# The dense layer of a four-block transformer: two sequences a turn, 512-column products, weights split once

### What does this kernel compute?

```python
x = x + _L0_attn_ref(_layernorm(x), ...)          # 16 heads of 16
x = x + _L0_ffn_ref(_layernorm(x), ...)           # 64 experts, top 8

# _L1_attn_ref, per sequence, on _layernorm(x)
q, k, v = split(silu(x @ w_qkv.T))                # 16 heads, 128 each
out = causal_decay(q @ k.T) @ v                   # exp(-s * (i - j)) for j <= i
out = norm_w * out * rsqrt(mean(out ** 2) + 1e-6)
x = x + (sigmoid(x @ w_gate.T) * out) @ w_out.T

# _L1_ffn_ref, on _layernorm(x)
x = x + (silu(x @ w_gate.T) * (x @ w_up.T)) @ w_down.T
```

### What does the change do?

Layer 1 runs in four turns of two sequences. Query, key, gate and the feed-forward's first products have 512 columns, one PSUM bank each, where they had 256. Each weight unit is read from DRAM unsplit and split once, in the first turn (the feed-forward's in the second); both halves are stored in DRAM, and later turns load the pair back into a ring of five units of 1 MB. The last two heads' output weights, which were multiplied unsplit in fp32, are split as the rest. W1 is gone, as is its loading during the experts; the loops over turns are written out. A turn needs the expert rows of two sequences, so before layer 1 and in each turn there are 32 gathers where there were 16. In the first turn the second sequence's rows are combined while the first one's values are computed.

```diff
-OUT_SPLIT = H1 - 2
+NP = NB // 2
+PS = 2 * SEQ
+PT = 2 * TB
 RING = 4
...
+SLOTS = 5
+PART = DC * 512
...
+        rows = sb("rows", [P, TB * RING, D])
+        ring = sb("ring", [P, SLOTS, 2, PART], F32R)
+        raw = sb("raw", [P, 2, PART])
...
+        UNITS = []
+        for _t in range(NP + 1):
+            UNITS += [(_t, "V", i) for i in range(VG)] if _t < NP else []
+            UNITS += [(_t, "F", i) for i in range(HJ)] if _t > 0 else []
+            UNITS += [(_t, "H", i) for i in range(H1)] + [(_t, "O", 0)] if _t < NP else [(_t, "H", i) for i in range(2)]
+        PLACE = {u: n for n, u in enumerate(UNITS)}
+        SPLITS = [n for n, (t, kind, i) in enumerate(UNITS) if t == (1 if kind == "F" else 0)]
...
+            def load_raw(m):
+
+                if m >= 2:
+                    sp.wait_ge(S["d_wlo"], m - 1)
+                at = 0
+                for start, n in raw_pieces(*UNITS[SPLITS[m]][1:]):
+                    sp.dma_start(raw[:, m % 2, at:at + n], w1[:, start:start + n]).then_inc(raw_loaded[m % 2], 16)
+                    at += n
+
+            def store_unit(m):
+
+                n = SPLITS[m]
+                kind, i = UNITS[n][1:]
+                sp.wait_ge(S["d_wlo"], m + 1)
+                sp.dma_start(wsplit[stored_place(kind, i)][:, :, 0:unit_words(kind, i)],
+                             ring[:, n % SLOTS, :, 0:unit_words(kind, i)].bitcast(F32)
+                             ).then_inc(unit_moved[n % SLOTS], 16)
+
+            def load_unit(n):
+
+                kind, i = UNITS[n][1:]
+                slot_free(sp, n)
+                source = SPLITS[[UNITS[k][1:] for k in SPLITS].index((kind, i))]
+                sp.wait_ge(unit_moved[source % SLOTS], moved_count(source))
+                sp.dma_start(ring[:, n % SLOTS, :, 0:unit_words(kind, i)].bitcast(F32),
+                             wsplit[stored_place(kind, i)][:, :, 0:unit_words(kind, i)]
+                             ).then_inc(unit_moved[n % SLOTS], 16)
...
+            for n in range(len(UNITS)):
+                m = split_number(n)
+                if m is None:
+                    load_unit(n)
+                else:
+                    store_unit(m)
+                    if m + 2 < len(SPLITS):
+                        load_raw(m + 2)
...
             def gather_first(k):
                 top_expert = E - TOPK + k
                 pool.wait_ge(b_stored[0], 16 * (top_expert // 2 + 1))
                 pool.wait_ge(b_stored[1], 16 * ((top_expert + 1) // 2))
+                pool.sem_inc(S["pool_carrier"], 1)
                 gather_rows(0, k)
+                gather_rows(1, k)
 
...
+                        for n in (2 * h, 2 * h + 1):
+                            gather_rows(2 * b + 2 + n // TOPK, n % TOPK)
...
+            def three_passes(o, unit, step, at, hi, lo):
+
+                high_ready(unit)
+                for c in range(DC):
+                    for x_ in (hi, lo):
+                        pe.matmul(o, high(unit)[:, c * step + at:c * step + at + P], x_[:, c, :],
+                                  start=(c == 0 and x_ is hi), stop=False)
+                low_ready(unit)
+                for c in range(DC):
+                    ins = pe.matmul(o, low(unit)[:, c * step + at:c * step + at + P], hi[:, c, :],
+                                    start=False, stop=(c == DC - 1))
                 return ins
 
...
+                unit, at = (PLACE[b, "H", h + 2], HW) if h + 2 < H1 else (PLACE[b, "O", 0], (h + 2 - H1) * D)
+                high_ready(unit)
+                low_ready(unit)
+                for t in range(PT):
+                    for k, (g, W) in enumerate(((ghi, high(unit)), (ghi, low(unit)), (glo, high(unit)))):
...
+                        d_scores(b, h, 0)
                         if h + 1 < H1:
-                            d_project(b, h + 1)
+                            d_query(b, h + 1)
+                        elif ahead:
+                            d_trans3(b + 1, 1)
+                        d_scores(b, h, 1)
+                        if h + 1 < H1:
+                            d_key(b, h + 1)
+                            d_gates(b, h + 1)
...
+            def high_part(n):
+
+                m = split_number(n)
+                kind, i = UNITS[n][1:]
+                act.wait_ge(raw_loaded[m % 2], raw_count(m))
+                slot_free(act, n)
...
+                    words = unit_words(kind, i)
+                    ins = nc.scalar.activation(high(n)[:, 0:words], src[:, 0:words], ACT.Copy)
+                ins.then_inc(S["d_whi"], 1)
...
+                for t in range(PT):
+                    ins = nc.vector.scalar_tensor_tensor(out=x3[:, t, :],
+                                                         in0=bank[6 + t // 2][:, t % 2 * D:(t % 2 + 1) * D],
+                                                         scalar=rstdp[:, t:t + 1], in1=X[:, b * PT + t, :],
...
+                    if b == 0 and 1 <= j < 4:
+                        high_part(PLACE[1, "F", j + 4])
...
+            for i in range(VG):
+                high_part(PLACE[0, "V", i])
...
+            nc.vector.tensor_scalar(nrmh[:], nrm[:], 0.5, None, ALU.mult).then_inc(S["nrm_halved"], 1)
+            for i in range(2):
+                low_split(PLACE[0, "V", i])
             d_combine(0, TOPK - 1)
+            d_stats3(0)
             d_norm3(0)
-            d_low3(0)
-            dve.wait_ge(S["norm_loaded"], 16)
-            for h in range(H1):
-                ins = nc.vector.tensor_scalar(out_weights(h), out_weights(h), nrm[:, h:h + 1], 0.5,
-                                              ALU.mult, ALU.mult)
-            ins.then_inc(S["w1o_scaled"], 1)
-            dturn(0, True, True, False)
-            dturn(1, True, True, True)
...
```

More of the change, by code:

```diff
@@ L172, in stage @@
             return takes if len(takes) > 1 else takes[0]
[L175 to L186, removed]
+        take_a, take_s, take_r, take_b = stage(
+            ("layer0a", LAYER0A_WORDS, F32), ("layer0", LAYER0_WORDS, F32),
+            ("layer0_r", LAYER0_R_WORDS, F32R), ("layer0b", LAYER0B_WORDS, F32))
+        take = take_a
         vz = [take([TB, H0, 2 * HD0]) for _ in range(2)]
-        take_s, take_r = stage(("layer0", LAYER0_WORDS, F32), ("layer0_r", LAYER0_R_WORDS, F32R))
         xAhi, xAlo = (take_r([DC, SEQ], F32R) for _ in range(2))
@@ L203, in build @@
         W0o = take([DC, D])
+        take = take_b
         GW = take([DC, E])
@@ L234, in build @@
         rstdA = take([T // P])
-        take, take_r = stage(("experts", EXPERT_WORDS, F32), ("experts_r", EXPERT_R_WORDS, F32R))
+        rows = sb("rows", [P, TB * RING, D])
+        ring = sb("ring", [P, SLOTS, 2, PART], F32R)
+        raw = sb("raw", [P, 2, PART])
+        take, take_r, take_x = stage(("experts", EXPERT_WORDS, F32), ("experts_r", EXPERT_R_WORDS, F32R),
+                                     ("rows_first", TB * (COLUMNS - RING) * D, F32))
         WE = DC * 2 * FE
-        Wraw = [take([WE + D]) for _ in range(2)] + [
-            rows[:, CT * i:CT * (i + 1), :].rearrange("p a b -> p (a b)")[:, 0:WE + D] for i in range(2)]
+        Wraw = [take([WE + D]) for _ in range(HOMES)]
         Whi, Wlo = ([take_r([WE + D], F32R) for _ in range(2)] for _ in range(2))
@@ L246, in build @@
         yo = [take([CT, D]) for _ in range(2)]
[L249 to L262, removed]
+        rows_first = take_x([TB * (COLUMNS - RING), D])
+        take, take_r, take_b = stage(("layer1", LAYER1_WORDS, F32), ("layer1_r", LAYER1_R_WORDS, F32R),
+                                     ("layer1b", LAYER1B_WORDS, F32))
+        xh3 = take([PT, D])
+        x3 = take([PT, D])
+        vD = take([PT, C1])
+        x3hi, x3lo = (take_r([DC, PS], F32R) for _ in range(2))
+        ghi, glo = ([take_r([PS], F32R) for _ in range(2)] for _ in range(2))
+        x4hi, x4lo = (take_r([DC, PS], F32R) for _ in range(2))
+        qkD = [take_b([2, PS]) for _ in range(2)]
+        PD = [take_b([2, 3 * P]) for _ in range(2)]
+        sgF = [p.rearrange("p a b -> p (a b)")[:, 0:PS] for p in PD]
+        gD = [take_b([PS]) for _ in range(2)]
+        sq = [take_b([PS]) for _ in range(2)]
+        ssq = take_b([PS])
         xh4 = xh3
@@ L302, in use_number @@
[L302 to L329, removed]
+        def gathered(step, t):
+            at = step % COLUMNS if step < COLUMNS else step % RING
+            return rows[:, at * TB + t, :] if at < RING else rows_first[:, (at - RING) * TB + t, :]
+        def gather_step(q, k):
+            return 2 * k + q if q < 2 else q * TOPK + k
@@ new lines, in raw_count, with moved_count, high, low @@
+        def raw_count(m):
+            return 16 * sum(len(raw_pieces(*UNITS[SPLITS[i]][1:])) for i in range(m % 2, m + 1, 2))
+        def moved_count(n):
+            return 16 * (n // SLOTS + 1)
+        def high(n):
+            return ring[:, n % SLOTS, 0, :]
+        def low(n):
+            return ring[:, n % SLOTS, 1, :]
+        def multiplied(eng, n):
```

(176 more changed lines are left out.)

534 lines of the change are left out of this document (279 added, 255 removed).

### What did one profiled run look like?

How to read it: one execution, slowest core, us unless ns; L and a number is a source line. 1 busy time by engine, 2 the same in 40 slices (tenths; PEclk the granted TensorE clock), 3 DMA queues, 4 the chain that set the end, 5 groups by cost and what they waited for, 6 DMA issues and landing times.

```text
span 1389.5 us, 28357 instructions
## 1 busy us (share of the span) xinstructions
PE 1291.9 (93%) x9244; PEld 1153.4 (83%) x9244; DVE 998.9 (72%) x2071; ACT 800.2 (58%) x1543; POOL 454.4 (33%) x490
## 2 busy tenths in 40 slices
PE   5898874899999999599999999999999999999998
PEld 4566653788888888589899899999998998998997
DVE  5698874787777777667677676686776776776655
ACT  4232314566666666266666666666666666666663
POOL 1066777410111112433252261162263252341110
PEclk9999987999999999799999999999999999999999
DMA  9994234899999998400010010010010010000000
GB/s 304 422 373 145 99 130 163 288 312 305 311 299 314 302 310 302 139 25 23 17 43 13 16 55 1 18 50 0 26 42 8 26 34 15 30 23 1 9 1 8
DMA packets 58384, 173.68 MB, mean 125 GB/s; under 512 B 10064, under 2 KB 26960, under 8 KB 56144
## 3 DMA queue, kind: packets, MB, share of 16 engines
q1 hardware_dynamic: 35952, 103.61, 21.6%
q0 software_dynamic: 21504, 67.13, 14.8%
q10 hardware_dynamic: 864, 2.12, 0.4%
HBM read 86.83 MB, written 85.98 MB: 124 GB/s over the span
## 4 chain that ended last, share of the span: by engine, by line
PE 81%; issue 6%; POOL 5%; DVE 3%; DMA 2%; ACT 2%; another core or an unknown queue 0%; SPq 0%; POOLq 0%; DVEq 0%; ACTq 0%
PE bank L867 18%; PE bank L785 11%; PE bank L872 9%; PE bank L919 7%; PE bank L856 6%; PE bank L798 6%; POOL y_rows L448 5%; PE bank L902 4%; PE bank L892 4%; PE bank L773 4%; PE bank L960 3%; PE bank L903 2%; PE bank L893 2%; PE bank L642 1%; PE bank L613 1%
## 5 line engine op out<-in xcount | busy, mean ns | idle before, releaser
L867 PE MATMUL bank<-layer_r 128*128 128x256 f32 x2048 | 308.3, 288 | 9.4 <-issue 4.9
L1385 DVE TENSOR_TENSOR layer_r<-W,layer_r 128x1024 fp32r<-128x1024 f32 (+2 forms) x229 | 256.4, 1120 | 47.9 <-ACT layer_r L1204 47.8
L867 PEld LDWEIGHTS bank<-layer_r 128*128 128x128 f32 x2048 | 266.1, 191 | 14.1 <-issue 12.8
L1204 ACT ACTIVATE layer_r<-W 128x1024 fp32r<-128x1024 f32 (+2 forms) x226 | 221.6, 981 | 59.2 <-PE bank L919 37.4
L597 POOL TENSOR_TENSOR layer<-layer 128x256 f32<-128x256 f32 x120 | 87.3, 728 | 423.1 <-ACT layer L1279 422.6
L785 PE MATMUL bank<-experts_r 128*96 128x512 f32 x768 | 194.2, 402 | 0.5 <-DVE experts_r L1568 0.5
L556 POOL DMA_INDIRECT rows<-y_rows,sidx x128 | 169.9, 1328 | 49.2 <-issue 30.4
L872 PE MATMUL bank<-layer_r 128*128 128x256 f32 x1024 | 175.4, 283 | 0.0
L785 PEld LDWEIGHTS bank<-experts_r 128*96 128x96 f32 x768 | 121.3, 163 | 45.6 <-DVE experts_r L1568 0.7
L448 POOL DMA_INDIRECT y_rows<-W x128 | 130.8, 1022 | 62.9 <-issue 55.1
L872 PEld LDWEIGHTS bank<-layer_r 128*128 128x128 f32 x1024 | 145.6, 192 | 0.0
(11 more groups left out here) (147 smaller groups left out, 2327.8 us busy)
## 6 DMA issues: line engine op xcount, KB each, us to landing
y_rows<-D SPq DMA_DIRECT2D x32, 1024.0 KB, 39.1
experts<-y_rows POOLq DMA_DIRECT2D x64, 512.0 KB, 5.6
y_rows<-experts SPq DMA_DIRECT2D x64, 512.0 KB, 3.8
W<-in_w SPq DMA_DIRECT2D x32, 416.0 KB, 5.7
experts<-in_moe_in SPq DMA_DIRECT2D x34, 192.0 KB, 5.0
rows<-in_moe_in SPq DMA_DIRECT2D x30, 192.0 KB, 4.9
experts<-in_moe_down SPq DMA_DIRECT2D x34, 96.0 KB, 5.2
rows<-in_moe_down SPq DMA_DIRECT2D x30, 96.0 KB, 5.2
```

The lines of the kernel that those rows point to most:

```text
L867: pe.matmul(out, Whi1[s][:, c * step + at:c * step + at + P], x_[:, c, :], start=(n == 0 and c == 0 and x_ is hi), stop=False, skip_group_ ...
L1204: nc.scalar.activation(Whi1[i % 2][:, 0:W.shape[1]], W, ACT.Copy).then_inc(S["d_whi"], 1)
L1385: return nc.vector.tensor_tensor(dst, src, hi.bitcast(F32), ALU.subtract)
```

### What were the times without the change?

| | |
|---|---|
| three executions | 1392.66, 1398.99 and 1403.45 us; median 1398.99 |
| profiled execution | span 1389.5 us (its time is this span; the three above were timed by themselves) |
| busy | TensorE 93%, weight loads 83%, VectorE 72%, ScalarE 58%, GpSimd 33% |
| layer 1 | from about 580 us to the end |
| 700 to 800 us, inside layer 1 | TensorE busy 98.75 of 100 us, VectorE 71.57, ScalarE 65.27, GpSimd 34.96; granted clock 1.00; 25 GB/s |
| 560 to 615 us, experts to layer 1 | TensorE busy 40.45 of 55 us; granted clock 0.84 |
| chain that ended last | TensorE 81%, issue 6%, GpSimd 5%, VectorE 3%, DMA 2%, ScalarE 2% |

### What happened to the run time?

The edit hardly moved the run time (+0.33%).

The kernel became slightly slower: 1400.43 us median (1396.89 to 1407.16) against 1396.29 us for the kernel before, 20 executions of each, a ratio of 1.0033 with a 95% interval of 1.002 to 1.0047. Forecast was 7 us less; it is 4 to 5 us more.

The account below looks back on a forecast made before the run. Layer 1 was taken as bound by TensorE; about 24 us of gain against about 17 us of cost made 7 us off a 1398.99 us median. Forecast: 1390 us, range 1370 to 1410.

Parts of the forecast that it names:

- 24 us of gain: Layer 1: merged products about 13 us, last heads' output and fewer operand switches about 6, halved bubbles about 5.
- 17 us of cost: Around layer 1: first sequence's last rows 5 us later, tail about 6, first and second turns about 3 each.
- TensorE bounds layer 1, and taking the splitting off ScalarE and VectorE gains nothing by itself.: Layer 1, 700 to 800 us: TensorE busy 98.75 us, so splitting was off the path; gain by itself nothing.
- Wider products, fewer switches, fewer bubbles: about 24 us.: Layer 1: 1536 merged products save about 13 us, output and operand switches about 6, half the turns' bubbles about 5.
- The ring keeps up.: Later turns: reloading about 29 MB in some 177 us needs 160 GB/s; the experts' stage moved 300.
- The doubled gathers delay the first sequence by 5 us.: Before layer 1: gathers of 1.30 us each on GpSimd double; the first sequence's last rows come 5 us later.
- The first turn waits about 3 us for units to be read, split and stored, the second about 3.: Layer 1: first turn waits for units read, split and stored, second for the feed-forward's; about 3 us each.
- The tail costs about 6 us.: Tail on four row tiles: two more 0.48 us residual steps, more statistics and scalings, longer evictions; about 6 us.
- The strongest way to the other side: Layer 1: gathers and squares fill GpSimd, VectorE delays masks and gates, larger first-turn stalls; 1410 us; slower given 0.20.

### Why was the prediction wrong?

The forecast was 7 us faster, from 24 us of gain and 17 us of cost. The kernel took 4.6 us more (ratio 1.0033). The gain came as forecast; the cost was mis-sized, above all at the start of layer 1, which is the main cause of the outcome: the first product of layer 1 came 31.4 us after the experts, 19.3 before. With the second sequence's 16 gathers left out there alone, 8.2 of these 12.1 us returned and the kernel was faster than the one before (ratio 0.9951); with the first turn's splits moved later as well, it took 0.9919.

Point by point:

- *TensorE bounds layer 1, and taking the splitting off ScalarE and VectorE gains nothing by itself.* Right as far as the traces show; no run took the splitting away alone. TensorE was busy 98.75% of the time inside layer 1 before. VectorE's busy time fell by 230 us and ScalarE's by 207 over the span, and the kernel didn't get faster.
- *Wider products, fewer switches, fewer bubbles: about 24 us.* Right in sum. A pair of sequences takes 191.0 us in the middle of layer 1 instead of 197.1; four pairs make 24.4 us.
- *The ring keeps up.* Right, though the 177 us a turn from which the traffic was reckoned doesn't fit the gain that was forecast: a turn took 191.0. From 800 to 900 us TensorE was busy the whole time, at 218 GB/s of traffic.
- *The doubled gathers delay the first sequence by 5 us.* This is the step that failed most: right in mechanism, less than half in size, as its rows landed 12.1 us later against the end of the experts. Of this, 8.2 us are a later issue of the last gather (15.9 us after the experts, 7.7 before). The doubled queue alone, in which that gather is the thirtieth instead of the sixteenth at 1.30 us each, explains 3.9 of them, near the forecast; the queue also began 2.1 us later, for a reason that stays open, and its gathers took 2.2 us longer in sum. The other 3.9 us are the landing, 6.74 us instead of 2.83, for which the forecast had no term: with the stores of the first split units held back it was 5.24 us, so the stores make 1.5; the gather itself took 0.9 us longer beside a split on VectorE; the remaining 1.5 was not taken apart. Without the second sequence's gathers 3.9 of the 12.1 us stay, most of it because ScalarE then splits the last value units ahead of its copy of the first transposes. Reordering does not help: with all gathers of the first sequence first, the wait of 23.7 us fell to 13.4, a wait of 8.5 us appeared before the second sequence, and the time was the same (1.0032).
- *The first turn waits about 3 us for units to be read, split and stored, the second about 3.* The first was undersized. TensorE waited 2.10 us for the second sequence's rows to be combined and 4.69 us ahead of the heads, and then ran at half clock: its first 18 products of the heads took 6.46 us, against 4.21 with the wait gone. That is about 9 us, some 7.5 more than in the old first turn, whose eight value tiles took 12.7 us at a pace of 11.3. In the 4.69 us TensorE did not wait for weights: ScalarE stood at a split that waited for its weights, with the emptying of the last value tile behind it. Moving the splits alone cut the wait to 0.69 us and the time to 1390.67 us (0.9964). The second turn cost less than forecast: a wait of 1.34 us where later turns show 0.73.
- *The tail costs about 6 us.* It was 9.2: what follows the last attention grew from 15.9 to 25.1 us beside the feed-forward itself, all of it ahead of the feed-forward's first product. No run took it apart.

The sum now closes from the traces: -24.4 for the four pairs, +12.1 before the first product, about +7.5 in the first turn and +9.2 in the tail make +4.4; from the experts' end the profiled executions differ by +4.3.

The Trainium skill, page "TensorE: Matmul & The Clock Gate", section "Architectural detail: the array is 16× 32×32, not 1× 128×128", says that ScalarE's and VectorE's queues are strict first in, first out. The trace agrees: the last value tile was emptied at 630.31 us, right behind the split of 629.16, though its product had ended at 626.25.

The strongest way to the other side that was named had two parts. GpSimd falling behind inside every turn did not happen: the turns after the second have no wait above 0.73 us until the tail. Larger stalls in the first turn did, as told above.

### What carries over to other kernels?

When a change doubles the unit of work, the steady gain can be read from two or three rows, and it came out here; what decides is everything that runs once per pipeline (the fill, the first turn, the drain), because it doubles too and nothing hides it. Lay the queue of the engine that feeds the start end to end and count it to its last entry; that gave 3.9 of the 12.1 us here. Then ask what else the change sends in just that stretch, as the larger part came from there: a later start, longer gathers, a slower landing and splits in the way. And where an engine does work for later (a split three heads ahead) between steps that are due now, put the due step first: ScalarE, with 42% load, held TensorE for 4.69 us.

### What did the runs show of the hardware?

- A wait of TensorE can cost more than its length. After 4.69 us of waiting the granted clock was 0.50 from 630.9 to 633.7 us, which is the 1.2 GHz level, and the next six 512-column products took 0.45 us each; the eighteen that take 4.21 us at full clock took 6.46, and from 637.4 us on the clock was 1.00. After a wait of 2.10 us in the same trace it stayed at 1.00, though after a wait as long in the run without the second sequence's gathers it was 0.50 from 604.2 to 606.0 us; after one of 0.69 us, with the splits moved later, no product was slowed. The Trainium skill, page "TensorE: Matmul & The Clock Gate", section "What's actually happening", puts it that "the default state is throttled, and activity releases the throttle". The trace agrees: the granted clock was 0.53 while TensorE stood idle from 569.65 to 593.30 us and 1.00 from 601.1 to 611 us, behind 42 filler products and four transposes.
- A gather that GpSimd issues while VectorE splits a weight unit of 128x1024 lasts until after the split. In the kernel before, which stores no split units, 47 of the 128 gathers took over 1.5 us; each of them began 0.15 to 0.51 us after the start of such a split, which takes 1.22 us, and ended 2.08 to 2.19 us after the split's start. Gathers with nothing under way on VectorE in their first microsecond took 0.99 to 1.09 us. One of the 47, beside a split that ran from 612.00 to 613.22 us:

```profile
612.15 1.95 POOL L556 DMA_INDIRECT rows<-y_rows,sidx  x1 [0.30 <-issue]
```

In the changed kernel the first sequence's last gather was hit so: it was issued at 585.54 us, 0.20 us after a split began, and took 1.90 us. With the stores held back it was again the one at the split (584.48 us, 1.96 us), so the stores are not the cause.
